# One core, attention and a mixture of experts: static engine orders laid anew, four buffers for outgoing expert rows

## What was changed

Most of it alters only the numbers and rules of the scheduler, and with them the static order. A dependency between two stages of one engine counts with at most 60 ns of lag (`OWN_LAG`). The last unit's turn, norm and back are due at 0, so they go first once they can start. Durations of norm, half, proj and sum are altered. A scatter gets a size, so that it queues with the large transfers, whose rate falls from 280 to 250 bytes per ns. The paces of attention and of the experts end 20 us earlier. In the program itself, the rows that go out to the scatter have four buffers in place of two: the two new ones lie in `resid`, which the query and key stage used before, and the copy into the first of them waits for that stage's last reader.

```diff
--- before.py
+++ after.py
@@ -71,6 +71,7 @@
 QKS = B * 2 * (H * HD // P) * (T // BANK)
 BANKS = 8
 ZS = 6
+YSLOTS = 4
 LATE = NT - TB
 WROW = DC * (2 * F + D)
 WSLOTS = 5
@@ -150,6 +151,7 @@
 
 HAND = 50
 LAG = {"PE": 205, "ACT": 170, "DVE": 140, "POOL": 150, "SP": 50}
+OWN_LAG = 60
 ROOM = {"nat": 3, "s": 3, "y": 2, "qk": 2, "v": 2}
 
 
@@ -234,7 +236,7 @@
                 held[frees[0]] -= 1
             for later in follow[key]:
                 same = later[0] == engine and later[1][0] == stage[0]
-                ready[later] = max(ready.get(later, 0), end if same else end + lag)
+                ready[later] = max(ready.get(later, 0), end if same else end + min(lag, OWN_LAG) if later[0] == engine else end + lag)
                 waiting[later].discard(key)
                 if not waiting[later]:
                     open_.setdefault(later[0], {})[later] = ready[later]
@@ -248,10 +250,10 @@
 NEG_LAG = 8000
 SPREAD = 0.6
 LAST_DUE = 40000
-RATE = 280
+RATE = 250
 SMALL = 65536
 WARM = 60
-PACE = dict(attention=(60000, 425000), experts=(90000, 375000))
+PACE = dict(attention=(60000, 405000), experts=(90000, 355000))
 
 
 def make_plan():
@@ -385,27 +387,28 @@
            ("y", u, c) if js[0] == 0 else None, "c")
         if last_of_half(n):
             due = due_at[g + 1]
-            dve(("turn", u, c), 640, [("PE", ("pv", g))], due - 1000, ("y", u, c))
-            dve(("norm", u, c), 900, [("DVE", ("turn", u, c)), ("PE", ("v", NT - 1))], due - 1000)
+            turn_due = due - 1000 if u < UNITS - 1 else 0
+            dve(("turn", u, c), 640, [("PE", ("pv", g))], turn_due, ("y", u, c))
+            dve(("norm", u, c), 680, [("DVE", ("turn", u, c)), ("PE", ("v", NT - 1))], turn_due)
             if u % 2:
                 after = [("DVE", ("norm", u - 1, c)), ("DVE", ("norm", u, c))]
                 if u == 1:
                     after += [("PE", ("list",))]
                 if u > G:
                     after += [("PE", ("proj", HALF * c + HALF - 1))]
-                dve(("back", u, c), 640, after, due)
+                dve(("back", u, c), 640, after, due if u < UNITS - 1 else 0)
             tiles = range(TB * (u // G) + HALF * c, TB * (u // G) + HALF * (c + 1))
             if u == G + G // 2 - 1:
                 for t in tiles:
                     pdue = due + 5000 * (t % HALF) + 5000
                     pe(("half", t), 427, [("DVE", ("back", u, c))], pdue, ("half", t))
-                    dve(("half", t), 335, [("PE", ("half", t)), ("POOL", ("residual", t))], pdue, ("half", t))
+                    dve(("half", t), 400, [("PE", ("half", t)), ("POOL", ("residual", t))], pdue, ("half", t))
             if u % G == G - 1:
                 for t in tiles:
                     pdue = due + 4000 * (t % HALF) if t < LATE else due + LAST_DUE * (1 - c)
                     pe(("proj", t), 853 if t < LATE else 427, [("DVE", ("back", u, c))], pdue, ("proj", t))
                     after = [("PE", ("proj", t)), ("POOL", ("residual", t))]
-                    dve(("proj", t), 335, after + ([("DVE", ("sum", t))] if t >= LATE else []), pdue, ("proj", t))
+                    dve(("proj", t), 400, after + ([("DVE", ("sum", t))] if t >= LATE else []), pdue, ("proj", t))
 
     for i in range(MAX_TILES):
         due = m0 + (m1 - m0) * i / MAX_TILES
@@ -424,9 +427,9 @@
         job("ACT", ("tanh", i), 280, [("PE", ("gu", i))] + ([("DVE", ("hid", i - 2))] if i >= 2 else []), due + 1000)
         dve(("hid", i), 780, [("ACT", ("tanh", i))] + ([("PE", ("d", i - 2))] if i >= 2 else []), due + 1000, ("gu", i))
         pe(("d", i), 853, [("DVE", ("hid", i))], due + 2000, ("d", i))
-        job("ACT", ("yo", i), 280, [("PE", ("d", i))] + ([("POOL", ("scatter", i - 2))] if i >= 2 else []), due + 2000,
+        job("ACT", ("yo", i), 280, [("PE", ("d", i))] + ([("POOL", ("scatter", i - YSLOTS))] if i >= YSLOTS else []) + ([("POOL", ("lo", QKS - 1))] if i == 2 else []), due + 2000,
             frees=("d", i))
-        job("POOL", ("scatter", i), 1300, [("ACT", ("yo", i))], due + 2000, lag=1800)
+        job("POOL", ("scatter", i), 1300, [("ACT", ("yo", i))], due + 2000, lag=1800, size=131072)
 
     for t in range(NT):
         after = [("POOL", ("scatter", MAX_TILES - 1)), ("SP", ("store", QKS // 2 - 1)), ("DVE", ("gates",))]
@@ -434,7 +437,7 @@
             after += [("DVE", ("sum", t - ZS))]
         job("SP", ("z_load", t), 450, after, m1 + 1000 * t, lag=2000, size=262144)
         after = [("SP", ("z_load", t)), ("DVE", ("proj" if t < LATE else "half", t))]
-        dve(("sum", t), 912, after, m1 + 1000 * t)
+        dve(("sum", t), 960, after, m1 + 1000 * t)
         job("SP", ("out", t), 450, [("DVE", ("sum" if t < LATE else "proj", t))], m1 + 1000 * t + 500, lag=2000, size=131072)
     order, bank_of = p.run()
     return order, bank_of, p
@@ -571,7 +574,8 @@
         bv_wide = xgt[:, 0, :, :]
         tanh = sb("tanh", [P, 2, F])
         hid = sb("hid", [P, 2, F])
-        yo = sb("yo", [P, 2, D])
+        yo_own = sb("yo", [P, 2, D])
+        yo = [yo_own[:, 0, :], yo_own[:, 1, :], resid[:, 0, 0:D], resid[:, 1, 0:D]]
         z = stage[:, :, :, :].rearrange("p a b t -> p (a b t)").bitcast(F32).rearrange("p (r k d) -> p r k d", k=2, d=D)
 
         row_hot = yt[:, :, :].rearrange("p c t -> p (c t)").bitcast(BF16).rearrange("p (k t r) -> p k t r", k=2, r=P)
@@ -629,7 +633,7 @@
         gather_in = [sem(f"gather_in{i}") for i in range(2)]
         tanh_ready = sem("tanh_ready")
         hid_step = sem("hid_step")
-        scatter_out = [sem(f"scatter_out{i}") for i in range(2)]
+        scatter_out = [sem(f"scatter_out{i}") for i in range(YSLOTS)]
         z_in = [sem(f"z_in{i}") for i in range(ZS)]
         summed = sem("summed")
         out_done = sem("out_done")
@@ -716,8 +720,8 @@
 
             def load_z(t):
                 if t == 0:
-                    for s in range(2):
-                        sp.wait_ge(scatter_out[s], 16 * len(range(s, MAX_TILES, 2)))
+                    for s in range(YSLOTS):
+                        sp.wait_ge(scatter_out[s], 16 * len(range(s, MAX_TILES, YSLOTS)))
                     for s in qk_out:
                         sp.wait_ge(s, 16 * PARTS * QKS // 4)
                 if t >= ZS:
@@ -818,8 +822,8 @@
             def scatter(i):
                 wait_freed(pool, ("d", i))
                 pool.indirect_dma_start(out=z_d, out_offset=bass.IndirectOffsetOnAxis(ap=slots[:, i:i + 1], axis=0),
-                                        in_=yo[:, i % 2, :], in_offset=None, bounds_check=2 * N - 1, oob_is_err=False)\
-                    .then_inc(scatter_out[i % 2], 16)
+                                        in_=yo[i % YSLOTS], in_offset=None, bounds_check=2 * N - 1, oob_is_err=False)\
+                    .then_inc(scatter_out[i % YSLOTS], 16)
 
             def mask(g):
 
@@ -923,9 +927,11 @@
 
             def copy_yo(i):
                 bank = wait_filled(act, ("d", i))
-                if i >= 2:
-                    act.wait_ge(scatter_out[i % 2], 16 * (i // 2))
-                act.mul(yo[:, i % 2, :], psum[:, bank, 0:D], 0.5).then_inc(freed[bank], 1)
+                if i == 2:
+                    act.wait_ge(qk_lo, QKS)
+                if i >= YSLOTS:
+                    act.wait_ge(scatter_out[i % YSLOTS], 16 * (i // YSLOTS))
+                act.mul(yo[i % YSLOTS], psum[:, bank, 0:D], 0.5).then_inc(freed[bank], 1)
 
             walk("ACT", {"weights_qk": load_qk_weights, "weights_v": load_v_weights, "load": load_first_k, "ln": store_xn, "xnt": copy_xnt, "v": copy_v, "hi": qk_hi_part, "mid": qk_mid_part, "gates": gates, "exp": exps,
                          "xgt": copy_xgt, "tanh": silu_gate, "yo": copy_yo})
```

## What the kernel has to compute

```python
xn = _layernorm(x, axis=-1)
# attention, 16 heads of 16, causal, float32
q = jnp.einsum('btc,hcd->bhtd', xn, Wq) + bq[None, :, None, :]
k = jnp.einsum('btc,hcd->bhtd', xn, Wk) + bk[None, :, None, :]
v = jnp.einsum('btc,hcd->bhtd', xn, Wv) + bv[None, :, None, :]
scores = jnp.einsum('bhtd,bhsd->bhts', q, k) * HEAD_DIM ** -0.5
y = jnp.einsum('bhts,bhsd->bhtd', softmax(scores + causal), v)
attn = y.transpose(0, 2, 1, 3).reshape(B, T, H * D) @ Wo + bo
# 8 experts, each token goes to its best two
topk_logits, selected = jax.lax.top_k(xn @ Wr, 2)
router_probs = jax.nn.softmax(topk_logits, axis=-1)
for e in range(8):
    w_e = jnp.where(selected == e, router_probs, 0.0).sum(axis=-1, keepdims=True)
    g = jnp.clip(jax.nn.silu(xn @ Wg[e]), -7.0, 7.0)
    out = out + ((g * (xn @ Wu[e])) @ Wd[e]) * w_e
x = x + attn + out
```

## Baseline

| what | us |
|---|---|
| median of 3 runs | 439.85 (439.01 to 441.23) |
| the profiled execution: its time | 441.87 |
| the profiled execution: its span in the trace | 439.9 |
| TensorE busy in the span | 413.3 (94%) |
| VectorE busy | 333.1 (76%) |
| ScalarE busy | 222.9 (51%) |
| GpSimd busy | 195.2 (44%) |
| mean granted TensorE clock | 0.977 of full |

### Its profile

The page is one execution under the profiler, slowest core; times in us unless marked ns, Lnnn a source line. Parts: engine busy times, 40 slices in busy tenths (PEclk is TensorE's granted clock), DMA queues, the critical chain, the costliest instruction groups (busy, mean ns, idle before and its releaser), DMA issues.

```text
span 439.9 us, 8150 instructions
## 1 busy us (share of the span) xinstructions
PE 413.3 (94%) x2755; PEld 246.0 (56%) x2755; DVE 333.1 (76%) x1043; ACT 222.9 (51%) x511; POOL 195.2 (44%) x223
## 2 busy tenths in 40 slices
PE   8898979989999998999999998999999999999983
PEld 8586424665364355456656484657746565656332
DVE  6827999999989759786677865687488859971795
ACT  1563362434636755645553535454375447456860
POOL 5331267485064267347853464234735256113320
PEclk9999969999999999999999997999999999999996
DMA  7289896697086149525952389124795323300681
GB/s 236 70 218 199 280 205 220 214 292 268 0 167 164 40 155 233 175 98 181 217 225 95 110 192 288 37 98 173 179 257 157 130 96 114 97 24 6 235 282 58
DMA packets 40372, 71.33 MB, mean 162 GB/s; under 512 B 5893, under 2 KB 30598, under 8 KB 40332
## 3 DMA queue, kind: packets, MB, share of 16 engines
q0 software_dynamic: 9360, 39.99, 28.3%
q1 hardware_dynamic: 27132, 26.76, 24.2%
q10 hardware_dynamic: 3840, 4.08, 3.5%
HBM read 55.85 MB, written 15.60 MB: 162 GB/s over the span
## 4 chain that ended last, share of the span: by engine, by line
PE 68%; DVE 18%; DMA 5%; issue 4%; ACT 3%; POOL 1%; SPq 0%; ACTq 0%; DVEq 0%; POOLq 0%
PE psum L1352 13%; PE psum L1313 13%; PE psum L1274 13%; PE psum L1293 11%; PE psum L1361 7%; DVE psum L995 5%; PE psum L1205 4%; PE psum L1229 3%; DVE mxa L998 2%; PE psum L1335 2%; DMA expert_rows<-yo,slots 2%; ACT probs L908 2%; DMA bqk<-in_bqk 2%; DVE x L1055 2%; PE psum L1342 1%
## 5 line engine op out<-in xcount | busy, mean ns | idle before, releaser
L908 ACT ACTIVATE probs<-psum 128x512 f32<-128x512 f32 (+1 forms) x320 | 151.7, 583 | 41.2 <-PE psum L1293 40.7
L995 DVE CUSTOM_DVE_ANT_0 psum<-psum,maskrow 128x128 f32<-128x128 f32 (+3 forms) x256 | 121.6, 503 | 17.3 <-PE psum L1274 16.9
L1274 PE MATMUL psum<-packk,packq 96*128 96x512 bf16 (+3 forms) x384 | 95.1, 332 | 4.7 <-ACT yo L928 1.7
L1293 PE MATMUL psum<-packq,packk 99*128 99x512 bf16 (+3 forms) x384 | 94.3, 338 | 3.6 <-ACT probs L908 2.5
L998 DVE TENSOR_REDUCE mxa<-psum 128x1 f32<-128x512 f32 x128 | 87.5, 684 | 6.9 <-PE psum L1274 6.9
L1313 PE MATMUL psum<-probs,v 128*32 128x512 f32 (+3 forms) x768 | 75.6, 501 | 1.6 <-POOL probs L835 1.2
L835 POOL TENSOR_SCALAR_AFFINE_SELECT probs<-probs 128x512 f32<-128x512 f32 (+1 forms) x48 | 40.6, 849 | 56.5 <-ACT probs L908 56.3
L1274 PEld LDWEIGHTS psum<-packk,packq 96*128 96x128 bf16 x384 | 34.9, 98 | 54.4 <-issue 18.3
L1293 PEld LDWEIGHTS psum<-packq,packk 99*128 99x128 bf16 x384 | 33.9, 99 | 48.1 <-issue 11.7
L820 POOL DMA_INDIRECT expert_rows<-yo,slots x39 | 39.3, 1008 | 30.5 <-issue 15.5
L922 ACT ACTIVATE tanh<-psum 128x256 f32<-128x256 f32 x39 | 14.9, 383 | 70.0 <-PE psum L1352 70.0
(11 more groups left out here) (122 smaller groups left out, 457.5 us busy)
## 6 DMA issues: line engine op xcount, KB each, us to landing
qk_parts<-stage SPq DMA_DIRECT2D x24, 256.0 KB, 3.1
stage<-expert_rows SPq DMA_DIRECT2D x16, 256.0 KB, 4.0
packq<-qk_parts SPq DMA_DIRECT2D x16, 192.0 KB, 6.8
packk<-qk_parts SPq DMA_DIRECT2D x14, 192.0 KB, 7.0
x<-in_x SPq DMA_DIRECT2D x4, 512.0 KB, 6.3
packq<-qk_parts SPq DMA_DIRECT2D x16, 128.0 KB, 7.5
xn_rows<-probs ACTq DMA_DIRECT2D x4, 512.0 KB, 14.5
out<-x SPq DMA_DIRECT2D x16, 128.0 KB, 3.1
```

The source lines that it names most:

```text
L908: act.activation(probs[:, g % RING, h, 0:width], psum[:, bank, 0:width], ACT.Exp, scale=SCALE)\
L995: ins = dve.tensor_tensor_reduce(out=chunk, in0=chunk, in1=maskrow[:, BANK - width:], scale=1.0, scalar=NEG, op0=ALU.add, op1=ALU.max, acc ...
L1274: pe.matmul(psum[:, bank, 0:width], packq[0:MAXROW, u % SLOTS, i // HALF, h, P * (i % HALF):P * (i % HALF + 1)], packk[0:MAXROW, u % SLOTS ...
L1293: ins = pe.matmul(psum[:, bank, at:at + width], packk[0:KROWS, u % SLOTS, j // HALF, h, P * (j % HALF):P * (j % HALF + 1)], packq[0:KROWS, ...
```

## Expected

The prediction took TensorE to bound the kernel until 400 us, and the planned order of VectorE's last turn and sums to delay the end. It summed 439.85 - 2.7 - 0.3 to about 436.9 us, range 433.5 to 440.5.

## Timing with the edit

Change in run time: -1.6%.

The changed kernel takes 434.1 us (median of 4 runs, 432.24 to 434.49) where the kernel before takes 440.54 us (median of 4, 439.01 to 441.79). The ratio is 0.9844, with a 95% interval of 0.9807 to 0.988: faster by 1.2 to 1.9%. The profiled executions have spans of 439.9 us before and 432.1 us after, a difference of 7.8 us, a little more than that of the medians.

A forecast was written before the change was run, and what follows sets the result against it.

The forecast's parts named there:

- the spread that was granted for the reshuffled order: Whole kernel: some 2.5 us either way around a mean of 0 for transfer size, rate and paces.
- the term of 0 for the larger transfer size, the lower rate and the earlier paces: Whole kernel: these only reshuffle an order on a very full engine, so their mean effect is 0.
- the row of buffer waits: Profile rows on ScalarE's waits: four buffers remove one wait of 4.7 us, of which TensorE felt 1.7 us.
- The term for the four buffers: ScalarE's wait for a buffer: removing it counts 0.3 us, since the new order moves such waits.
- The term for the last turn: Kernel's end: last projection begins 3.2 us earlier, near 430.5 instead of 433.68 us; 2.7 us counted as gained.
- the sums as what eats a part of the gain: Kernel's end: about three tiles of expert sums, 2.6 us, now run beside the projection's 3.67 us; last additions wait for both.
- The way to the other side: After the last expert tile: more exponentials or unfilled TensorE waits, 4 us or more, ending at 441.5; slower by over 0.5%: 0.13.

## Review

### Why the prediction was right in direction and half too small

The kernel got faster, as forecast: the ratio is 0.9844, about 6.4 us where 3.0 us were forecast, and 434.1 us lies near the lower edge of the range, 433.5 to 440.5. That it still lies inside is owed to the spread that was granted for the reshuffled order; the largest part of the gain was not foreseen.

**The main cause is that the new order removes a stall of TensorE near 265 us and the fall of its clock behind it.** In the kernel before, ScalarE waited 4.65 us for a scatter to leave one of two buffers, with all exponentials behind that wait; TensorE was busy for only 1.92 us of the 3.90 us up to 269.9, and its granted clock then fell to 0.50 for 6.8 us. Together that put it 4.9 us further behind the starts that the scheduler had planned. In the kernel after TensorE is busy for all of these 3.90 us and the clock stays at 1.00. The 4.9 us are most of the 6.15 us by which the last product with v starts earlier; the remaining 1.3 us are other small stalls and a smaller lag from the start on, less a fall of the clock at 100 us that the kernel after has. One of the stalls was a wait of 1.27 us at 175 us for VectorE's part of an expert tile. The stall near 265 us goes in more than one way: by four buffers in the old order (437.97 us against 441.49, ratio 0.9919), by the new order with two buffers (434.24 us), and by the change with the old paces, where TensorE is busy for all of the 10 us from 260 on.

**The new paces do more than that: they shorten the plan.** The two pace numbers alone, put into the kernel before, took it to 431.84 us (ratio 0.9814). ScalarE still waited 4.04 us for a buffer there, but TensorE had other products laid and was not idle there, and the last product with v was planned 1.8 us earlier. The whole change with the old paces took 438.22 us (0.9943): the stall was gone, but that product was planned for 420.1 us instead of 417.35. So the rest of the change lengthens the plan, by 2.8 us under the old paces and by 1.9 us under the new ones (415.45 to 417.35), and the new paces win that back.

**The step that failed is the term of 0 for the larger transfer size, the lower rate and the earlier paces, which were taken to only reshuffle the order.** They were given no term because TensorE was full between 350 and 400 us. But full in one stretch is not full in all: between 260 and 270 it was busy for 8.02 us of 10, with half clock behind it. The prediction let one stretch stand for all, although the row of buffer waits named a stall of 1.7 us. And the paces alone are worth 1.8 to 2.8 us of planned time.

**The term for the four buffers, 0.3 us, was mis-sized for the old order and right for the new one.** The prediction took 1.7 us that TensorE felt and cut it to 0.3. In the old order four buffers alone gave 3.5 us (437.97 against 441.49), since in the profiled execution the fall of the clock behind the stall costs more (3.1 us) than the stall (1.8 us). In the new order two buffers take 434.24 us and four take 434.1: nothing that shows. Buffers and order remove the same stall, so their gains don't add.

**The term for the last turn, 2.7 us, came out at 1.7 us** (from the start of the last product with v to the end, 12.9 us before and 11.2 after). The prediction had reciprocal, division and turn back follow the turn at once, and the projection begin 3.4 us or so behind the last product with v. It begins 4.8 us behind it, because a due time only breaks ties: the scheduler takes what can start first, and a stage that needs the turn's result counts as ready 60 ns later than a sum that is ready now. So a sum slips into each gap. But even with the two stages moved right behind the turn, so that the projection began 3.35 us behind and ran in 1.97 us at full clock, only 0.4 us more came of it (one run): VectorE's sums and additions fill the time up to 429.0 us. The prediction did name the sums as what eats a part of the gain, and took too little for them.

**The way to the other side**, more unfilled waits of TensorE in the new order, did not show: between 400 us and the last product with v TensorE is idle for 0.80 us instead of 1.65, and in the whole span for 22.4 us (432.1 less 409.7 busy) instead of 26.6 (439.9 less 413.3).

What stays open is which stage, moved by the paces, matters most, and which of the other scheduler changes (transfer size, rate, lag, durations) takes the stall away under the old paces; they were not run one by one. The order of TensorE's stages differs in 804 of 993 places between the two kernels, and in 573 with the paces alone. Whether the kernel with the paces alone is truly faster than the whole change isn't settled either: their intervals against the kernel before, 0.9793 to 0.9834 and 0.9807 to 0.988, overlap.

### What to carry to other kernels

Take a wait on an engine that isn't the bottleneck for what the bottleneck has laid behind it: 4.65 us of waiting cost 4.9 us in one order and 4.04 us of waiting cost nothing in another. Where a static plan exists, subtract its start times from those in the trace: flat stretches and a few jumps show at once where the chip loses time, which busy shares of large stretches hide. And price a stall of TensorE with what its clock does behind it, and count an extra buffer and a better order once, not twice, when both remove the same stall.

### What the runs showed of the hardware

- A scatter of 128 rows of 1 KB takes from 2.1 us to 10.6 us from issue to landing within one execution. The median was 4.2 us. The plan of the kernel before counts 3.1 us for each (1.3 us of GpSimd and 1.8 us of lag), less than the median, and 9.2 us passed in the case that cost time.
- Half clock doesn't show in TensorE's busy time: in 6.8 us at clock 0.50 it was busy for 6.80 us, with 26 matmuls started, and in the next 6.8 us at full clock busy for 6.80 us as well, with 64 (of other widths, so the ratio of the two counts is not that of the clocks).
- After an idle time of 3.97 us ahead of the last projection it ran in 3.75 us at half clock, and after 2.48 us of idle in 1.97 us at full clock.
- Two kernels with one order in common (two and four buffers in the new order) stayed 0.2 to 0.3 us apart in their lag behind the plan from 110 us on, though the executions of one kernel scatter by some 2 us. It is not always so: with four buffers in the old order the lag grew by 0.8 us between 20 and 100 us, where it stayed the same in the kernel before with that order. So a difference of half a us in one stretch of two single traces needs a cause that the traces show.
